# Mixture-of-experts kernel: order of the first expert tiles' copies, of the experts' table and of one layer's loads

## The diff under test

Layers 0 and 2: the turned rows of slots 0 and 1 and the weights of slot 1 are copied ahead of the shared rows 11 and 12 on VectorE. Layer 3: both weight copies stand before shared row 14, the turned rows of slot 0 before shared row 15, and TensorE makes the down product of shared tile 15 before the up product of slot 0. Layer 1: both weight copies stand before the first turned rows. In all layers the three operations that make `etab` move from `places` to behind `slots`, and ScalarE waits for the first weight copy before it reads the table. In layer 1 SyncE's load of `Wqv` (1 MB, for layer 2's attention) and of two rows waits until the first two gathers have landed.

```diff
@@ sync
                 if l == 1:
-                    sp.wait_ge(idx_ready, l + 1)
+                    for u in range(NB[l]):
+                        sp.wait_ge(xs_in[u], 16 * (XU[l][u] + 1))
                     sp.dma_start(Wqv, a["Wqv"]).then_inc(xw_in, 16)
@@ tensor
-                    if i + 2 >= ns + (1 if NL[l] else 0 if ns else 2) and i + 2 < n:
+                    if i + 2 >= ns + (1 if SHARED[l] else 2) and i + 2 < n:
                         take(i + 2 - ns)
-                    downward(i)
+                    if l < 3 or i != ns - 1:
+                        downward(i)
+                    if l == 3 and i == ns - 2:
+                        downward(i + 1)
+                        take(0)
                     if NL[l] and i + 2 == ns:
                         take(0)
@@ scalar
                     if is_slot(l, i):
+                        if j == 0:
+                            act.wait_ge(w1_ready, SLOT_TILES * l + 1)
                         e = act.value_load(etab[0:1, j:j + 1], min_val=0, max_val=E - 1)
@@ vector
                     then(v.tensor_copy(tilef, posi))
+
+                def table():
                     then(v.tensor_tensor(tcmp, ...))
                     then(v.tensor_reduce(tsum, tcmp, AX.X, ALU.add))
                     then(v.tensor_scalar(etab[:, :], tsum, float(E - 1), None, ALU.min))
@@ vector, layers with a shared expert
+                        if l < 3 and i == ns - 2:
+                            take_e(0)
+                        if l < 3 and i == ns - 1:
+                            expert_weights(1)
+                            take_e(1)
+                        if l == 3 and i == ns - 1:
+                            take_e(0)
                         shared_rows(i)
                         if i == NF[l] + (8 if l == 3 else 3):
                             slots()
+                            table()
                         if i == ns - 3:
                             v.wait_ge(w_in, 16 * E * (l + 1))
-                            if NL[l]:
+                            if l < 3:
                                 v.wait_ge(xb_low, 8 * NT * (l + 1))
-                            else:
-                                take_e(0)
                             expert_weights(0)
-                        if i == ns - 2:
-                            take_e(0 if NL[l] else 1)
-                        if i == ns - 1 and NL[l]:
-                            take_e(1)
+                            if l == 3:
+                                expert_weights(1)
+                    if l == 3:
+                        take_e(1)
                 else:
                     choose()
                     gates()
                     places()
                     hots(0, NCH)
                     slots()
+                    table()
                     v.wait_ge(w_in, 16 * E * (l + 1))
+                    expert_weights(0)
+                    expert_weights(1)
                     take_e(0)
-                    expert_weights(0)
                     take_e(1)
-                expert_weights(1)
```

## The program it belongs to

```python
for l in range(4):
    x = x + tanh(g_xattn[l]) * xattn_l(layernorm(x), ctx_1024, ...)
    x = x + tanh(g_ffn[l]) * ffn_l(layernorm(x), ...)

def ffn_l(t):                       # t: 2048 tokens x 256
    scores = t @ gate_w.T           # 8 experts
    top_w, top_i = top_k(scores, 2) # weights normalized (softmax, or sigmoid and sum)
    shared = act(t @ sw1) @ sw2     # layers 0, 2, 3; hidden 1024, 1024, 512
    routed = sum over k of top_w[k] * (act(t @ ew1[top_i[k]]) @ ew2[top_i[k]])
    return shared + routed          # layer 1: no shared expert, hidden 512, two up matrices
```

## Baseline

| | |
|---|---|
| median of 3 runs | 1843.27 us (1835.62 to 1845.15) |
| profiled execution, its own time | 1836.31 us |
| its span | 1834.4 us |
| mean granted TensorE clock | 0.955 |
| TensorE matmul busy | 1698.5 us (93%) |
| VectorE busy | 856.7 us (47%) |
| ScalarE busy | 479.1 us (26%) |
| GpSimd busy | 653.9 us (36%) |
| chain that ended last | PE 85%, DVE 7%, DMA 3%, issue 2%, ACT 2%, POOL 1% |

### One profiled run, no edit

How to read it: one execution, slowest core, us unless ns; L and a number is a source line. 1 busy time by engine, 2 the same in 40 slices (tenths; PEclk the granted TensorE clock), 3 DMA queues, 4 the chain that set the end, 5 groups by cost and what they waited for, 6 DMA issues and landing times.

```text
span 1834.4 us, 31737 instructions
## 1 busy us (share of the span) xinstructions
PE 1698.5 (93%) x11266; PEld 1543.1 (84%) x11266; DVE 856.7 (47%) x1858; ACT 479.1 (26%) x1536; POOL 653.9 (36%) x650
## 2 busy tenths in 40 slices
PE   7999999999899998599996799999999999998994
PEld 5898999999677777499996688898999998898993
DVE  4343222222587886545553543443333334574443
ACT  2421111111455554011110221322223222322321
POOL 3101333333376665134453211003333332305662
PEclk9999999999998999599998898999999999899997
DMA  8052222222710000222233600242222227203446
GB/s 314 24 221 62 36 39 38 35 39 39 285 30 25 29 29 27 78 41 47 47 53 90 267 12 18 93 161 58 36 36 41 36 33 272 88 27 67 70 72 164
DMA packets 74085, 145.62 MB, mean 79 GB/s; under 512 B 9659, under 2 KB 62191, under 8 KB 69071
## 3 DMA queue, kind: packets, MB, share of 16 engines
q0 software_dynamic: 32144, 45.93, 14.5%
q1 hardware_dynamic: 41791, 97.67, 14.1%
HBM read 101.76 MB, written 41.81 MB: 78 GB/s over the span
## 4 chain that ended last, share of the span: by engine, by line
PE 85%; DVE 7%; DMA 3%; issue 2%; ACT 2%; POOL 1%; SPq 0%; DVEq 0%; POOLq 0%; ACTq 0%
PE ps L612 34%; PE ps L626 29%; PE ps L765 3%; PE ps L736 3%; PE ps L1037 2%; PE ps L1028 2%; PE ps L751 2%; PE ps L579 1%; PE ps L594 1%; DVE W L1411 1%; PE ps L801 1%; DVE xn L1380 1%; PE ps L930 1%; PE ps L933 1%; PE ps L726 1%
## 5 line engine op out<-in xcount | busy, mean ns | idle before, releaser
L626 PE MATMUL ps<-W,misc 128*128 (+1 forms) x2200 | 505.0, 381 | 5.2 <-ACT misc L1101 3.5
L626 PEld LDWEIGHTS ps<-W,misc 128*128 128x128 f32 x2200 | 406.8, 191 | 56.2 <-ACT misc L1101 5.1
L549 POOL DMA_INDIRECT y_rows<-tiles,idx x127 | 208.5, 1642 | 471.3 <-DVE tiles L1769 464.2
L612 PEld LDWEIGHTS ps<-xT,X 128*128 128x128 f32 x2496 | 292.1, 193 | 11.8 <-issue 8.0
L1101 ACT ACTIVATE misc<-ps,b1T 128x128 f32<-128x128 f32 x660 | 182.5, 379 | 453.9 <-PE ps L612 453.9
L612 PE MATMUL ps<-xT,X 128*128 128x128 f32 x2496 | 293.1, 276 | 6.8 <-issue 6.8
L535 POOL DMA_INDIRECT tiles<-xn_rows,idx x137 | 139.3, 1017 | 273.2 <-DVEq L1736 194.8
L612 PEld LDWEIGHTS ps<-xT,W 128*128 128x128 f32 x1872 | 223.9, 194 | 8.3 <-issue 4.5
L612 PE MATMUL ps<-xT,W 128*128 128x128 f32 x1872 | 224.8, 277 | 3.4 <-issue 3.3
L1746 DVE COPY X<-W 128x2048 f32 x78 | 103.3, 1324 | 227.8 <-PE ps L612 227.8
L612 PE MATMUL ps<-arena,W 128*128 128x128 f32 x1280 | 157.3, 282 | 1.4 <-issue 1.4
(11 more groups left out here) (277 smaller groups left out, 1967.3 us busy)
## 6 DMA issues: line engine op xcount, KB each, us to landing
W<-in_w SPq DMA_DIRECT2D x18, 2048.0 KB, 17.4
W<-in_w SPq DMA_DIRECT2D x8, 1536.0 KB, 18.9
W<-in_w SPq DMA_DIRECT2D x9, 1024.0 KB, 17.7
y_rows<-X SPq DMA_DIRECT2D x64, 128.0 KB, 1.9
X<-y_rows SPq DMA_DIRECT2D x16, 512.0 KB, 7.1
xn_rows<-W SPq DMA_DIRECT2D x24, 256.0 KB, 2.1
tiles<-xn_rows,idx POOLq DMA_INDIRECT x137, 2.8
y_rows<-zb POOLq DMA_DIRECT2D x1, 2176.0 KB, 11.2
```

The lines of the kernel that those rows point to most:

```text
L549: pool.indirect_dma_start(y_rows[0:ROWS_ALL, :], bass.IndirectOffsetOnAxis(ap=idx[:, j:j + 1].bitcast(U32), axis=0), ysl[u], None, compute ...
L612: m = pe.matmul(ps[2 * u + c // 4][:, c % 4 * P:(c % 4 + 1) * P], w1[l][j % 2][:, at:at + P] if is_slot(l, i) else W[:, E * WSIZE[l] + at: ...
L626: m = pe.matmul(ps[4 + 2 * bank_set(l, i)][:, 0:D], hT[l][:, i % 2, c * P:(c + 1) * P], W[:, bass.ds(e * WSIZE[l] + (DK * UP[l] + c * D), D)],
```

## On the chip

Faster: a run takes 0.76% less time than it did.

| | before | changed |
|---|---|---|
| median | 1842.67 us (10 runs, 1835.62 to 1848.07) | 1826.89 us (10 runs, 1819.36 to 1839.39) |
| ratio | | 0.9924, 95% interval 0.9899 to 0.9949 |
| profiled execution, its span | 1834.4 us | 1819.7 us |
| mean granted TensorE clock | 0.955 | 0.956 |

The kernel is faster by 0.76% (0.51% to 1.01%), by the ratio 14.0 us of 1842.67, with 9.4 to 18.6 us as the interval.

The account below looks back on a forecast made before the run. TensorE, 93% busy, was taken to bound the kernel, with idle time at slot entries removable. Layer 1's 5.3 us, layers 0 and 2's 7.2 and layer 3's 5 summed to 17.5 us (0.95%): 1826 us, range 1813 to 1838.

Parts of the forecast that it names:

- 3 us for the gather: Layer 1's entry: issue to turning takes 6.2 us beside Wqv's load; holding that load back saves 3 us.
- 1.2 us for the table: Layer 1's entry: the table's three operations, near 1.2 us, leave the path to the indices.
- the up product's start 5.3 us earlier: Layer 1's entry: the up product starts near 770.2 instead of 775.47, as table and weight copies fill VectorE.
- forecast 7.2: Layers 0 and 2: waits of 2.21 and 2.66 us vanish, 1.5 us slow clock may return, slot 0's rows add 0.8.
- The 1.5 us of slow clock in layer 2: Layer 2, slot 1's up product: it took 5.34 us against layer 0's 3.81, so 1.5 us may return.
- forecast 5: Layer 3's entry: 2.99 us wait filled, slot 1's 2.05 us shrinks to about 0.5, its product gives 1.2; taken as 5.
- paced by TensorE: Slots behind each entry: TensorE sets their pace, so the gain should reach the end.
- The strongest way to a slower kernel in the forecast: Lower granted clock elsewhere, and Wqv's load slowing later gathers enough to stall slots 2 and 3: near 1853 us; slower 0.04.
- The other half of that way: The earlier dense stretch costs granted clock elsewhere; with the stalls from Wqv's load, near 1853 us.

Follow-up runs that it names:

- the two kernels with only one part of the change: The kernel before with layer 3's part alone (single profiled execution, 1842.8 us), and the kernel before with layer 0's part alone (single execution, 1852.77 us).

## Afterwards

### Why the prediction was right, and where a term was off

**The main cause of the measured outcome.** TensorE bounds the kernel, and the change took out time in which it stood idle, and some of the slow clock behind it, at the entry into the expert slots of each of the four layers (from VectorE's first operation on the experts' counts to the first finished slot row): 2.62, 4.57, 4.86 and 6.07 us in the two profiled executions, 18.1 us together, of which the timed runs show 14.0 us (9.4 to 18.6; ratio 0.9924). With the new order in layers 0, 2 and 3 alone, and layer 1, the table and the load as before, the three entries gave 13.4 us and the timed runs 9.4 us (4.8 to 14.2). The part of layer 1 was never timed apart; its 4.57 us are read from traces.

**The forecast of the whole held.** It said 1826 us, 0.95% faster, from a sum of 17.5 us. Measured were 1826.89 us and 0.76%; the entries by themselves gave 18.1 us. The forecast sum lies toward the upper end of the timed interval, 9.4 to 18.6 us. That the median came within 1 us of 1826 is in part luck: by the ratio the gain was 14.0 us, 3.5 less than the sum, and within the entries layer 1 gave 0.7 us less and layer 3 1.1 us more than forecast.

**Layer 1: the mechanism was right, the gain 4.6 us instead of 5.3.** The forecast took 3 us for the gather, once the 1 MB load of `Wqv` no longer runs beside it. From issue to turning the gather took 6.2 us with the load and 3.0 without, with nothing else changed. It took 1.2 us for the table; the stretch from the counts to the copy of the gates, which stands right behind the rows' indices, shrank from 22.65 to 21.43 us. And it put the up product's start 5.3 us earlier; it came 5.06 us earlier, counted from the first count operation. What was left out is the clock of that product, which begins at 1.2 GHz and ends at 2.4. It took 9.90 us in the changed kernel, 9.41 before, and so 0.5 us of the start were given back before the first row was done. Whether the earlier start brings that is not shown: in four kernels with layer 1 as before, where the product starts at the same place, it took 8.80, 9.16, 9.41 and 10.33 us.

**The pieces of layer 1 hide each other in part.** By the up product's start the load held back alone gave 3.21 us, the table and the copies' order without it 2.77, and all together 5.06, 0.9 less than their sum. The overlap is VectorE: the table and two weight copies fill it until 1.0 us behind the turning of the rows, once these land early. So with the load put back into the changed kernel the product started 2.29 us later, not 3.2. By the whole entry the same runs gave 3.31, 3.60 and 4.57 us and lost only 0.97, but there the product's own length is mixed in, 8.57 us with the load put back and 9.90 without. The old order of copies, put back alone, made the product start 0.77 us later.

**Layers 0 and 2: 7.48 us, forecast 7.2.** The waits of 2.21 and 2.66 us before slot 1's product, which the forecast counted in full, are gone, since VectorE now copies weights and turned rows under the down product ahead. Slot 0's products start 0.17 and 0.63 us earlier, 0.8 together, as forecast. The 1.5 us of slow clock in layer 2 came back too (slot 1's product went from 5.34 to 3.73 us); but that such time is there to come back is not sure. In a kernel that kept layer 2's old order and its wait of 2.67 us the product took 3.81 us; in three others with the wait it took 5.29 to 5.39.

**Layer 3: this is the term that was mis-sized, 6.07 us, forecast 5.** The forecast filled the whole wait of 2.99 us for the gather, took 1.5 us of the 2.05 before slot 1's product and 1.2 us of slow clock under it. That makes 5.7 us; it took 5 and gave no reason. The down product moved ahead did fill the gather's time, but slot 0 then waited 1.14 us for VectorE's copy of its turned rows, so the two waits, 5.04 us before, became 1.14 and 0.52: 3.4 us less, not 4.5. Half of the 1.14 is the table, whose move the forecast counted in layer 1 alone: without the move slot 0 waited 0.56 us. The move in turn takes 0.76 us from the stretch ahead of the indices, which the forecast put at nothing. And the slow clock was under more than slot 1's product: that went from 3.14 to 2.05 us, 1.1 less, and the turning and the down product behind it from 0.64 and 2.26 to 0.38 and 1.89 us, 0.6 less. The rest, 0.2 us, is spread over smaller pieces.

**The slots behind do carry the gain on.** The forecast said that they are paced by TensorE. From the first to the last slot row both kernels took 274.87 us in layer 0 and 139.57 in layer 3; layer 1 took 205.86 and 205.73, layer 2 274.87 and 274.66. TensorE was busy in all but 0.6 us of each. The strongest way to a slower kernel in the forecast, that the load of `Wqv`, moved later, would stall slots 2 and 3 of layer 1, did not come true: it was issued at 771.21 us, and in the first 5 us of slots 0 and 1's products, which take 9.90, the DMA engines were 92% busy at 306 GB/s. The stretch of layer 1's slots behind took 205.73 us, before 205.86. The other half of that way, a lower clock elsewhere, is the next point.

**A loss in the profiled pair that the runs don't lay at the change's door.** The stretch from layer 0's last slot row to layer 1's entry, which holds layer 1's attention, took 6.39 us longer in the changed kernel's trace, at a granted clock of 0.93 instead of 0.95; in 100 us of the attention itself it was 0.91 instead of 0.99. Eight traces of this stretch run from 291.5 us at 0.95 to 311.4 us at 0.88. One of the long ones, 308.8 us, is of a kernel whose layers 0 to 2 are those of before, so the change is not needed for it. Nor was the clock lower on the whole: its mean was 0.953 over the ten timed executions of the changed kernel and 0.952 over seventeen of the kernel before. And at the same 0.956 the changed kernel's three executions took 1821.57 to 1825.64 us, three of the kernel before 1834.31 to 1841.06, so the gain is not a chance of the clock. The Trainium skill, TensorE: Matmul & The Clock Gate, section "What's actually happening", calls the warm-up "run-variable" with the phase at which a kernel starts; this spread lies in the middle of a kernel, and no run here shows what sets it. What starts a long stretch stays open. Whether the change makes them somewhat more frequent, and whether that is the 4 us by which both timed midpoints fall short of their entries' sums (14.0 of 18.1, 9.4 of 13.4), stays open: either sum lies within its interval.

### What to carry to other kernels

Where one engine is busy throughout and idle only at the borders of stages, the sum of those few waits, read from the timeline with what the copying engine does meanwhile, is a good forecast: 17.5 us against 18.1 in the traces and 14.0 (9.4 to 18.6) in the timed runs. Move copies for the next stage ahead of work whose result nobody waits for, and fill a gather's flight with a product that is ready. Don't let a large load for a later stage start on the signal that also starts the transfer on the critical path. Gains on one entry are not additive, so what a single edit is worth must be read with the others in place: the same held load let the product start 3.2 us earlier alone and 2.3 us earlier beside the rest.

### What was unexpected about the hardware

The stretch from layer 0's last slot row to layer 1's entry, which holds layer 1's attention, with the same 1660 TensorE instructions, took between 291.5 us (granted clock 0.95) and 311.4 us (0.88) in eight profiled executions. That is 20 us, more than the whole change, and it makes a single execution no measure of a change of 1%: the two kernels with only one part of the change had profiled executions of 1842.8 and 1852.77 us, beside 1848.89 for the kernel before, though each part showed its full 5.9 and 2.6 us at its place. The marks around a stretch are what can be compared.

A wait of 2.7 us on TensorE was followed by a stretch at the lower clock in three of four traces: 5.29 to 5.39 us for a product that otherwise takes 3.81. A wait of 2.2 us before the same product of layer 0 was followed by none in three of three traces, and one of 2.05 us in layer 3, some 6 us behind another of 3 us, by one in three of three (3.04 to 3.48 us for a product of 2.05). And the product that begins at 1.2 GHz at layer 1's entry took 8.80 to 10.33 us in four executions in which it started at the same place, so a gain of half a microsecond there can't be read from one trace.
